# Window probabilities scaled on two engines instead of one, under a new order of all pieces

### What does this kernel compute?

```python
def local_attention(q, k, v):            # 8 heads of 64, windows of 128 rows
    ...
    sim = jnp.einsum('bhwid,bhwjd->bhwij', bq, bk)
    mask = (i < j) | (i > j + WINDOW) | (j == -1)
    sim = jnp.where(mask, -jnp.finfo(sim.dtype).max, sim)
    attn = jax.nn.softmax(sim, axis=-1)
    out = jnp.einsum('bhwij,bhwjd->bhwid', attn, bv)
    return out.reshape(b, h, n, d)
```

### What was edited?

The scaling of the two odd heads of a half moves from VectorE's `nm` to a new ScalarE piece `na`, which waits for the reciprocal of `nm` (`s_rsw`). The transposes `H` wait for both. VectorE's reciprocal also waits for the `na` of two tiles earlier, whose buffer it overwrites. `na` is added to the table, every begin time in the table is replaced, and with them the order on all engines and the banks change. `PERIOD` goes from 323.83 to 320.84.

```diff
@@ H, TensorE
                         pe.wait_ge(s_pn, at("nm", n, f))
+                        pe.wait_ge(s_pa, at("na", n, f))
@@ ScalarE
+                    elif k == "na":
+                        n, f = ids
+                        act.wait_ge(s_rsw, at("nm", n, f))
+                        act.wait_ge(s_exp, at("ex", n, f, 1))
+                        c = 0 if n % NT else HQ
+                        for i in range(2):
+                            h = 4 * f + 1 + 2 * i
+                            pw = PW[:, pw_at(f, 1, i) + c:pw_at(f, 1, i) + KW]
+                            last = act.activation(pw, pw, ACT.Copy, scale=rsw[:, n % 2, h:h + 1])
+                        last.then_inc(s_pa, 1)
@@ nm, VectorE
+                        if n >= 2:
+                            dve.wait_ge(s_pa, at("na", n - 2, f))
                         dve.reciprocal(rsw[:, n % 2, 4 * f:4 * f + 4], smw[:, n % 2, 4 * f:4 * f + 4]).then_inc(s_rsw, 1)
                         dve.wait_ge(s_rsw, at(*piece))
                         c = 0 if n % NT else HQ
-                        for q in range(2):
-                            for i in range(2):
-                                h = 4 * f + q + 2 * i
-                                pw = PW[:, pw_at(f, q, i) + c:pw_at(f, q, i) + KW]
-                                last = dve.tensor_scalar(pw, pw, rsw[:, n % 2, h:h + 1], None, ALU.mult)
+                        for i in range(2):
+                            h = 4 * f + 2 * i
+                            pw = PW[:, pw_at(f, 0, i) + c:pw_at(f, 0, i) + KW]
+                            last = dve.tensor_scalar(pw, pw, rsw[:, n % 2, h:h + 1], None, ALU.mult)
                         last.then_inc(s_pn, 1)
@@ the table
-PERIOD = 323.83
+PERIOD = 320.84
 BEGIN = {
...
```

More of the change, by code:

```diff
@@ L165, in adaln_kernel @@
         s_rsw, s_pn = sem("prob_inverse_sums"), sem("probs_normalised")
-        s_pz = sem("prob_pads_zero")
+        s_pz, s_pa = sem("prob_pads_zero"), sem("odd_probs_normalised")
         s_ht, s_hc, s_hv = sem("window_probsT_done"), sem("probsT_copied_by_act"), sem("probsT_copied_by_dve")
@@ L961 @@
 NB = BATCH
-BY_TILE = ("E", "F", "G", "H", "I", "J", "Y", "ev", "sq", "fc", "ex", "hc", "oh", "ss", "x0", "x1", "tm", "nm", "hv", "ol",
+BY_TILE = ("E", "F", "G", "H", "I", "J", "Y", "ev", "sq", "fc", "ex", "na", "hc", "oh", "ss", "x0", "x1", "tm", "nm", "hv", "ol",
            "jr", "yr", "pw", "ad", "kk", "xs")
 BY_LAYER = ("D", "N", "Wg", "Wa", "dh", "dl", "nh", "nl", "ls", "lt", "lk", "ge", "us", "uh", "ul")
-PERIOD = 323.83
+PERIOD = 320.84
 BEGIN = {
[195 rows of a table removed]
[200 rows of a table added]
 }
```

### Where does the old version spend its time?

How to read it: one execution, slowest core, us unless ns; L and a number is a source line. 1 busy time by engine, 2 the same in 40 slices (tenths; PEclk the granted TensorE clock), 3 DMA queues, 4 the chain that set the end, 5 groups by cost and what they waited for, 6 DMA issues and landing times.

```text
span 2805.9 us, 70201 instructions
## 1 busy us (share of the span) xinstructions
PE 2601.4 (93%) x25068; PEld 1761.0 (63%) x25068; DVE 2358.9 (84%) x7199; ACT 1727.6 (62%) x4165; POOL 1316.3 (47%) x965
## 2 busy tenths in 40 slices
PE   2399998999999999999989999899999999999997
PEld 2166665666666665666666666566665666666665
DVE  3489898988879887898988989889887988889895
ACT  2147774577646776377754777457764677637784
POOL 1146443555436553455534644345543555335552
PEclk9799999999999999999999999999999999999999
DMA  5100001000000000000000000100000000000000
GB/s 168 37 1 6 8 9 36 4 7 7 20 23 5 8 6 22 20 6 7 6 26 16 6 9 9 36 3 6 7 20 23 5 8 5 22 20 6 7 5 20
DMA packets 58024, 46.75 MB, mean 17 GB/s; under 512 B 18466, under 2 KB 54988, under 8 KB 57556
## 3 DMA queue, kind: packets, MB, share of 16 engines
q1 hardware_dynamic: 53520, 35.14, 4.5%
q10 hardware_dynamic: 4164, 7.12, 0.8%
HBM read 25.42 MB, written 8.44 MB: 12 GB/s over the span
## 4 chain that ended last, share of the span: by engine, by line
PE 65%; DVE 15%; issue 5%; ACT 4%; POOL 4%; DMA 2%; DVEq 0%; POOLq 0%; ACTq 0%
PE ps L137 13%; PE ps L139 12%; PE ps L138 12%; PE ps L450 6%; PE ps L434 4%; PE ps L343 4%; PE ps L417 4%; PE ps L394 3%; DMA XS<-xu 2%; PE ps L302 2%; PE ps L362 2%; DVE ar_b L806 2%; DVE small L763 1%; DVE ar_b L822 1%; POOL small L939 1%
## 5 line engine op out<-in xcount | busy, mean ns | idle before, releaser
L594 ACT ACTIVATE ar_b<-ar_b,small 128x192 f32<-128x192 f32 (+1 forms) x1024 | 446.2, 438 | 107.3 <-DVE small L806 104.6
L939 POOL TENSOR_TENSOR small<-small,neg_half 128x16 f32<-128x16 f32 x128 | 385.5, 3012 | 182.3 <-DVE small L768 177.9
L943 POOL TENSOR_TENSOR ar_c<-ar_c 128x1024 f32<-128x1024 f32 x128 | 309.4, 2417 | 224.7 <-DVE ar_c L794 222.4
L806 DVE CUSTOM_DVE_ANT_0 ar_b<-ps,mask_t,small 128x192 f32<-128x192 f32 x896 | 321.7, 412 | 14.6 <-PE ps L417 12.6
L250 POOL TENSOR_SCALAR stats<-stats 128x2 f32<-128x2 f32 x128 | 36.1, 282 | 597.3 <-DVE stats L854 255.8
L137 PE MATMUL ps<-wqkv_hi,ht_hi 128*128 128x512 f16 x768 | 292.4, 381 | 0.0
L139 PE MATMUL ps<-wqkv_hi,ht_lo 128*128 128x512 f16 x768 | 291.1, 379 | 0.0
L138 PE MATMUL ps<-wqkv_lo,ht_hi 128*128 128x512 f16 x768 | 291.1, 379 | 0.0
L137 PE MATMUL ps<-ht_hi,w_hi 128*128 128x512 f16 (+1 forms) x704 | 272.3, 387 | 11.3 <-DVE ht_lo L758 11.3
L822 DVE TENSOR_SCALAR ar_b<-ar_b,rsw 128x192 f32<-128x192 f32 (+1 forms) x1024 | 273.1, 330 | 9.0
L139 PE MATMUL ps<-ht_hi,w_lo 128*128 128x512 f16 (+1 forms) x704 | 271.5, 386 | 0.0
(11 more groups left out here) (177 smaller groups left out, 6557.9 us busy)
## 6 DMA issues: line engine op xcount, KB each, us to landing
xu<-in_L_attn_x_dram SPq DMA_DIRECT2D x32, 256.0 KB, 2.9
out_dram<-xu SPq DMA_DIRECT2D x64, 128.0 KB, 2.7
XS<-xu SPq DMA_DIRECT2D x128, 63.5 KB
ar_a<-in_L_ffn_wqkv_dram ACTq DMA_DIRECT2D x1, 3072.0 KB, 17.0
modb<-mod_rows SPq DMA_DIRECT2D x8, 384.0 KB, 5.8
XS<-xu SPq DMA_DIRECT2D x112, 0.5 KB
ar_a<-in_L_wmod_dram SPq DMA_DIRECT2D x1, 1536.0 KB, 7.7
xu<-in_L_ffn_w_dram SPq DMA_DIRECT2D x1, 1364.0 KB, 9.3
```

The lines of the kernel that those rows point to most:

```text
L594: last = act.activation(pw, pw, ACT.Exp, bias=mnw[:, n % 2, h:h + 1], scale=-1.0, accum_out=smw[:, n % 2, h:h + 1])
L806: last = dve.tensor_tensor_reduce(out=PW[:, pw_at(f, q, i) + c:pw_at(f, q, i) + KW], in0=ps[:, bk, i * KW + c:(i + 1) * KW], in1=mask, sca ...
L939: pool.tensor_tensor(rinv[:, n % 4, :], ssm[:, n % 2, :], neg_half[:, 0:16], ALU.pow).then_inc(s_rinv, 1)
L943: pool.tensor_tensor(M1[:, n % 2, :], M1[:, n % 2, :], M2, ALU.add).then_inc(s_add, 1)
```

### How fast was the old version?

| what | before |
|---|---|
| median of 3 runs | 2806.47 us |
| profiled execution, its own time | 2807.64 us |
| its span in the trace | 2805.9 us |
| TensorE (PE) busy | 2601.4 us, 93% |
| VectorE (DVE) busy | 2358.9 us, 84% |
| ScalarE (ACT) busy | 1727.6 us, 62% |
| GpSimd (POOL) busy | 1316.3 us, 47% |
| chain that ended last, by engine | PE 65%, DVE 15%, issue 5%, ACT 4%, POOL 4%, DMA 2% |

### Did it help?

Change in run time: -0.28%.

The changed kernel takes 2798.92 us, the median of 9 runs (2795.59 to 2803.39), against 2806.47 us before (9 runs). The ratio is 0.9972 with a 95% interval of 0.9961 to 0.9982: 7.5 us less, where 16.5 less was forecast. The profiled execution has a span of 2796.9 us.

A forecast was written before the change was run, and what follows sets the result against it. The prediction took the kernel to be bound by TensorE, with VectorE close behind; 2806 us minus 16 us for fewer TensorE waits on VectorE gave 2790 us, range 2774 to 2808.

The forecast's parts named there:

- TensorE sets the time, VectorE close behind, and only TensorE's idle time can be won: Per 338 us stretch TensorE is busy some 325, VectorE 292 to 296; only about 13 us of TensorE idle is winnable.
- moving 512 scalings off VectorE is worth 16 us, a third of TensorE's waits for VectorE: VectorE's lighter queue removes a third of about 6 us of TensorE waits per batch: 2 us, over eight batches 16.
- a scaling on ScalarE takes 0.4 us, 26 us per batch, and the sum gets no term for it: ScalarE gains 512 copies with a scale, estimated 0.4 us each: 205 us, 26 per batch, leaving it busy about 72%.
- its strongest other way: ScalarE's in-order copies delay evictions and exponentials, 0.1 us in each of 256 halves: 26 us, time 2816; slower by over 0.2%: 0.14.
- a bound of 24 us: Cap on the gain from the lighter VectorE queue: the table's batch distance is 3.0 us shorter, which bounds it at 24.
- the scaling step of a half becomes shorter, 1.32 us to about 0.8: Four VectorE scalings in a row (1.32 us) become two per engine (0.66 and about 0.8); transposes could start some 0.5 sooner.

### Why was the prediction wrong in size?

The change made the kernel 7.5 us faster (2806.5 to 2798.9, ratio 0.9972, interval 0.9961 to 0.9982). The main cause of this outcome: ScalarE's scalings give back 29.6 us of what the lighter VectorE and the new order win. With ScalarE's scaling left out and all else as in the changed kernel, the time was 2769.3 us, 38.6 below the kernel before in the same rounds (2807.9). With ScalarE held just as long but TensorE not waiting for its result, it was 2785.8: 16.5 us are lost because ScalarE is held and its other pieces come later. The last 13.1 us, up to 2798.9, are lost because the transposes wait for the scaled odd heads. ScalarE's table loads, 110 in each of these kernels and in the one before, have no part in it.

- **Forecast: TensorE sets the time, VectorE close behind, and only TensorE's idle time can be won.** The first half held: TensorE is at 93% of the span before and after. The second did not. Of the 9.0 us by which the span is shorter, none came from TensorE's idle time (204.5 us before, 208.2 after); its busy time fell, 2601.4 to 2588.7 us, with the same instructions. The ends of matmul records are modelled, so short waits between pipelined instructions can be counted as busy. The mean granted clock was 0.984 before and 0.985 after; the kernel without ScalarE's scaling was 29.6 us faster than the changed one at 0.982, so the clock is not what orders these times.

- **Forecast: moving 512 scalings off VectorE is worth 16 us, a third of TensorE's waits for VectorE.** The size held: in the old order with the odd heads unscaled the kernel took 2793.4 us, 15.5 less than the kernel before in the same rounds (2808.9). The reason did not: in that run TensorE's waits before the output projection, before the transposes of the normalised rows and before the first products summed to 50.2 us, against 46.7 before; only the 6.1 us for the scalings themselves went. In the changed kernel two of the three shrank, and the one before the transposes of the normalised rows grew from 9.1 to 23.0 us in six batches. How the lighter VectorE wins this stays open: in the profiled executions the span is 16.1 us shorter, and 12.6 of these show as less busy time of TensorE with the same instructions. The relief itself was over-sized too: 512 scalings at 330 ns, 169 us, were forecast to leave VectorE, and its busy time fell by 118.7 us, as scalings in a row overlap.

- **Forecast: a scaling on ScalarE takes 0.4 us, 26 us per batch, and the sum gets no term for it.** The price of one was near: 439 ns mean, 446 for 192 columns. A pair holds the engine for 0.69 us, as the second starts 0.345 us behind the first, so ScalarE's busy time grew by 154.9 us and not by the forecast 205. The Trainium skill, "ScalarE: Activation LUTs", section "What ACT_TABLE_LOAD costs", gives about 280 ns + 0.833 ns per column for an ACTIVATE with one pointer operand and an overlap of about 93 ns, so as an estimate 0.44 us and 0.35 us; the trace agrees with both. **The missing term is the step that failed.** The prediction knew this cost only as its strongest other way, at 0.1 us for each of 256 halves, 26 us; the runs show 29.6 us, 0.12 us per half. With it alone the sum would have been 2806 - 16 + 30 = 2820 us, 21 too many, so a second term was missing too, with the other sign.

- **Left out by the forecast: what the new order is worth.** The prediction used the new table only as a bound of 24 us. The floor of the new order is 2769.3 us, that of the old order (the odd heads unscaled in both) 2793.4: with only two scalings per half anywhere, the new order saves 24.1 us. With all three terms the sum is 2806 - 16 - 24 + 30 = 2796 us, 3 below the measured time. The two errors left the forecast 9 us too low; had they not pulled in opposite directions, it would have been further off. Order and split can't be had one by one: the new order with all scalings on VectorE took 2844.6 us, the split in the old order, in the one placement tried, 2900.5.

- **Forecast: the scaling step of a half becomes shorter, 1.32 us to about 0.8.** It is the other way round. By the begin and end times in the trace, VectorE's four scalings of 192 columns in a row took 1.00 us before, not 1.32, because they overlap. From the end of the reciprocal to the last scaled head it was 1.04 us in the median of the 256 halves before, and it is 1.37 us after. In 103 of the 256 halves the transposes begin within 0.12 us of the end of ScalarE's pair, and in 63 of these VectorE's two scalings had ended over 0.5 us before ScalarE's. All 24.6 us of TensorE's idle time in front of these transposes lie in the 103 halves. Here is such a half in the timeline of the changed kernel (begin, duration, engine, line, instruction, in brackets the idle time before it and its releaser):

```profile
1574.94 0.18 DVE L828 RECIPROCAL rsw<-small 128x4 f32<-128x4 f32 x1 [0.40 <-ACT ar_b L595]
...
1575.16 0.55 DVE L834 TENSOR_SCALAR ar_b<-ar_b,rsw 128x192 f32<-128x192 f32 x2
...
1575.51 1.05 ACT L585 ACTIVATE ar_a<-ps 128x512 f32<-128x512 f32 x2
...
1576.46 0.58 ACT L566 ACTIVATE ar_b<-ps 128x512 f32<-128x512 f32 x1
...
1576.94 0.80 ACT L606 ACTIVATE ar_b<-ar_b,rsw 128x192 f32<-128x192 f32 x2
...
1577.84 0.71 PE L435 MATMUL ps<-id_f,ar_b 64*128 64x64 f32 x16 [0.38 <-issue]
```

The reciprocal is there at 1575.12 and VectorE's two heads at 1575.71. ScalarE works in its fixed order and first makes three copies out of PSUM (L585 twice, L566), starts its pair at 1576.94, 1.8 us after the reciprocal, and ends at 1577.74. TensorE starts 0.10 us later, after 0.38 us of idle time that the profile calls "issue". The Trainium skill, "PSUM — Partial Sum Buffer", section "Engine vs sequencer instructions", says that ScalarE's queue is strictly first in, first out; the timeline agrees.

Why it costs so much can be read from the order itself. In the new table two scaling pieces of one tile that follow each other on ScalarE, such as those of tile 2 (107.03 and 107.48), begin 0.45 us apart; the chip needs 0.69. For every other ScalarE piece the shortest distance on the chip and in the table agree within 0.03 us. With only 54 columns scaled the pair took 0.46 us, and the kernel 2774.1 us, 24.8 less than the changed one. So the pieces around the scaling stand where a cheaper one would leave room for them: with nothing on ScalarE the kernel took 2769.3 us, the first 0.46 us of a pair cost 4.8, the 0.23 us on top cost 24.8. Whether an order laid out for 0.69 us would win that back was not tried.

Most of the loss through ScalarE being held goes through one kind of its pieces, the copies of the transposed q and k out of PSUM. TensorE's scores waited for them 2.8 us with nothing on ScalarE, and 13.9 us with ScalarE held and nobody on TensorE waiting for the result: 11.1 of the 16.5 us. This is read from the waits in the two traces; no run delays these copies alone.

### What carries over to other kernels?

Moving work to the engine with the lower busy share is not free: price the piece on the new engine by how long it holds the queue, see in the timeline what stands behind it there, and give the sum a term for it. Where a fixed order is laid out by times, a new piece must go in with its measured duration; here the 0.23 us per pair that the table had no room for cost 24.8 us, more than three times what the change won. How much a table with the right duration would win back is not known. Test relief and burden apart, by leaving the moved work out altogether and by doing it on data that nobody waits for; here this split 29.6 us into 16.5 and 13.1.

### What did the runs show of the hardware that was not expected?

- A consumer that waits for two engines can show its wait as "issue", or as one for the engine that was done first. In the changed kernel 16.3 us of idle time before the transposes had no releaser and 7.0 us were put down to VectorE; both were waits for ScalarE, and only 1.5 us of idle time were left when the transposes did not wait for it. The sign is the constant distance of 0.10 us from the end of ScalarE's pair.
- TensorE's busy time as the profile counts it is not a fixed amount for fixed instructions: it was 2582 to 2611 us in the seven other kernels and 2601.4 in the kernel before.
- A scaling of 128x192 float32 with a factor per row takes 446 ns on ScalarE and a mean of about 330 ns on VectorE in the kernel before; a second one right behind adds 0.345 us on ScalarE. On VectorE the piece of a reciprocal and four scalings holds the engine for 1.14 us in the median and the one with two for 0.68, so there one adds 0.23 us.
